# Longhorn scan inside a fused two-layer block: where the first key and query rows are asked for, and how its inputs are finished

### What is the reference?

```python
xz = xn @ in_proj_w.T;  xl, z = split(xz, 2)
xc = silu(conv3(xl) + conv_b)                     # causal, three taps, by channel
dt_in, k, q = split(xc @ x_proj_w.T, [8, 16])     # 8 values each
dtv = dt_in @ dt_head_w.T
def step(S, (x_t, dt_t, k_t, q_t)):
    d = sigmoid(dt_t + dt_b)
    k2 = k_t * k_t
    d = d / (1 + d * sum(k2))
    S = S * (1 - d[:, None] * k2[None]) + (d * x_t)[:, None] * k_t[None]
    return S, S @ q_t + Dp * x_t
h_red = (ys * silu(z)) @ reduce_w.T
```

### What does the change do?

Six things are changed. The inputs' block asks for pair 0's rows only, and SyncE asks for pairs 1 to 3 as the first thing in the scan's block. The inverse of 1 + sum k2 is made chunk by chunk (matmuls of 128 columns) instead of once for 512 columns, and the squares already there are used for k2. The splits run on 24 partitions instead of 120, and the logarithm moves from behind them to between the second and third first parts; the row order of w_x and w_dt lets one copy bring dt, k and q. GpSimd makes the six diagonals of Dp in the inputs' block, which VectorE made in the scan's. The scan's block begins with a one-column sigmoid that depends on no matmul, and builds its first decay before its first dx. The first tile's weights and the convolution's are fetched during layer 0.

```diff
@@ -2102,6 +2102,9 @@
+DECAYS = slice(96, 96 + K3)
...
@@ -2116,7 +2119,7 @@
-def longhorn_inputs(nc, dram, xn, xc, xd, xd_parts, pick, broadcast, beside):
+def longhorn_inputs(nc, dram, ident, xn, xc, xd, xd_parts, pick, broadcast, first, d_diag, d_par, ls_loaded, beside):
...
@@ -2124,14 +2127,14 @@
+        w_first, conv_w, conv_b = first
+        weight = lambda i: w_in[i % 2] if i else w_first
...
-        conv_w, conv_b = s.sb("conv_w", [D, NT, 3]), s.sb("conv_b", [D, NT])
...
-        k_rows = acc[0][0:96]
...
@@ -2142,22 +2145,19 @@
-        S = {n: s.sem(n) for n in ("conv_loaded x_loaded w_a w_b padded xl_ready xl_stored first_tap second_tap third_tap "
+        S = {n: s.sem(n) for n in ("x_loaded w_a w_b padded xl_ready xl_stored first_tap second_tap third_tap "
                                    "xc_ready w_used xd_ready xd_stored cleared sq_done ks_ready log_done den_ready "
-                                   "spread_ready k_stored inv_ready k_ready nk2_ready part1_ready rest_ready part2_ready parts_ready "
+                                   "spread_ready inv_ready k_ready nk2_ready part1_ready rest_ready part2_ready parts_ready "
...
-                for i in range(NT):
-                    if i >= 2:
+                for i in range(1, NT):
+                    if i >= 3:
...
-                    if i == 0:
-                        sp.dma_start(flat(conv_w[:]), dram["lh_conv_w"]).then_inc(S["conv_loaded"], 16)
-                        sp.dma_start(conv_b[:], dram["lh_conv_b"]).then_inc(S["conv_loaded"], 16)
...
@@ -2171,9 +2171,8 @@
-                for p in range(NS // 2):
-                    fetch_keys(sp, broadcast, 0, p)
-                    fetch_queries(sp, broadcast, 0, p)
+                fetch_keys(sp, broadcast, 0, 0)
+                fetch_queries(sp, broadcast, 0, 0)
...
@@ -2182,18 +2181,22 @@
-                pool.memset(xd[:], 0.0).then_inc(S["cleared"], 1)
+                pool.memset(xd_parts[:], 0.0).then_inc(S["cleared"], 1)
...
+                pool.wait_ge(ls_loaded, 16 * 5)
+                for i in range(NT):
+                    nc.gpsimd.tensor_tensor(d_diag[:, i, :], ident[:], d_par[:, i:i + 1].broadcast_to([D, D]), ALU.mult)
...
                 def take_in(i):
-                    pe.wait_ge(w_loaded[i % 2], 16 * (i // 2 + 1))
+                    if i:
+                        pe.wait_ge(w_loaded[i % 2], 16 * ((i + 1) // 2))
...
                             pe.wait_ge(S["xl_stored"], (i - 1) * NCH + c + 1)
-                        mm = nc.tensor.matmul(xl_ps[:, c, :], w_in[i % 2][:], xn[:, c * CH:(c + 1) * CH], start=True,
+                        mm = nc.tensor.matmul(xl_ps[:, c, :], weight(i)[:], xn[:, c * CH:(c + 1) * CH], start=True,
...
@@ -2218,16 +2221,20 @@
-                    nc.tensor.matmul(xl_ps[32 * c:32 * c + 32, 0, :], sum_k[:], sq[:, c * CH:(c + 1) * CH], start=True,
-                                     stop=True, skip_group_check=True).then_inc(S["ks_ready"], 1)
-                pe.wait_ge(S["inv_ready"], 1)
+                    for x in range(NCH):
+                        at = c * CH + x * D
+                        mm = nc.tensor.matmul(xl_ps[32 * x:32 * x + 32, c, 0:D], sum_k[:], sq[:, at:at + D], start=True, stop=True,
+                                              skip_group_check=True)
+                    mm.then_inc(S["ks_ready"], 1)
                 for c in range(NCH):
-                    nc.tensor.matmul(xl_ps[0:XD, c, :], spread[:, c, :], inv[:], start=True,
-                                     stop=True).then_inc(S["spread_ready"], 1)
+                    pe.wait_ge(S["inv_ready"], c + 1)
+                    for x in range(NCH):
+                        mm = nc.tensor.matmul(xl_ps[0:XD, c, x * D:x * D + D], spread[:, x, :], inv[:, c * D:c * D + D],
+                                              start=(x == 0), stop=(x == NCH - 1), skip_group_check=True)
+                    mm.then_inc(S["spread_ready"], 1)
...
-                act.wait_ge(S["conv_loaded"], 32)
...
@@ -2254,22 +2261,24 @@
-                nc.scalar.activation(k_rows[32:32 + K3, :], flat(xd_ps[32:32 + K3]), ACT.Copy).then_inc(S["k_stored"], 1)
-                act.wait_ge(S["cleared"], 1)
-                nc.scalar.activation(xd[64:64 + K3, 0:T], flat(xd_ps[64:64 + K3]), ACT.Copy).then_inc(S["xd_stored"], 1)
-                act.wait_ge(S["xd_stored"], 1)
-                for c in range(NCH):
+                nc.scalar.activation(xd[0:96, :], flat(xd_ps[0:96]), ACT.Copy).then_inc(S["xd_stored"], 1)
...
+                def first_part(c):
...
-                    nc.scalar.activation(part1[:, cols], xd[:, cols], ACT.Copy).then_inc(S["part1_ready"], 1)
+                    nc.scalar.activation(part1[DECAYS, cols], xd[DECAYS, cols], ACT.Copy).then_inc(S["part1_ready"], 1)
...
+                first_part(0)
+                first_part(1)
+                act.wait_ge(S["spread_ready"], NCH)
+                act.wait_ge(S["xd_stored"], 1)
+                nc.scalar.activation(xd[0:NS, :], flat(xl_ps[0:NS]), ACT.Ln).then_inc(S["log_done"], 1)
+                first_part(2)
+                first_part(3)
...
-                    nc.scalar.activation(part2[:, cols], rest[:, cols], ACT.Copy).then_inc(S["part2_ready"], 1)
...
-                nc.scalar.activation(xd[0:2 * NS, 0:T], flat(xl_ps[0:2 * NS]), ACT.Ln).then_inc(S["log_done"], 1)
-                act.wait_ge(S["log_done"], 1)
-                nc.scalar.activation(xd[0:NS, 0:T], flat(xd_ps[0:NS]), ACT.Copy).then_inc(S["xd_stored"], 1)
+                    nc.scalar.activation(part2[DECAYS, cols], rest[DECAYS, cols], ACT.Copy).then_inc(S["part2_ready"], 1)
...
@@ -2289,28 +2298,29 @@
-                    nc.vector.scalar_tensor_tensor(out=rest[:, cols], in0=part1[:, cols], scalar=masks[:, 0:1],
-                                                   in1=xd[:, cols], op0=ALU.mult, op1=ALU.add).then_inc(S["rest_ready"], 1)
+                    nc.vector.scalar_tensor_tensor(out=rest[DECAYS, cols], in0=part1[DECAYS, cols], scalar=masks[DECAYS, 0:1],
+                                                   in1=xd[DECAYS, cols], op0=ALU.mult, op1=ALU.add).then_inc(S["rest_ready"], 1)
...
-                    nc.vector.scalar_tensor_tensor(out=xd_parts[:, cols], in0=part2[:, cols], scalar=masks[:, 1:2],
-                                                   in1=rest[:, cols], op0=ALU.mult, op1=ALU.add).then_inc(S["parts_ready"], 1)
...
-                dve.wait_ge(S["ks_ready"], NCH)
-                nc.vector.tensor_scalar(den[:], xl_ps[:, 0, :], 1.0, None, ALU.add).then_inc(S["den_ready"], 1)
-                dve.wait_ge(S["den_ready"], 1)
-                nc.vector.reciprocal(inv[:], den[:]).then_inc(S["inv_ready"], 1)
-                dve.wait_ge(S["k_stored"], 1)
+                    nc.vector.scalar_tensor_tensor(out=xd_parts[DECAYS, cols], in0=part2[DECAYS, cols], scalar=masks[DECAYS, 1:2],
+                                                   in1=rest[DECAYS, cols], op0=ALU.mult, op1=ALU.add).then_inc(S["parts_ready"], 1)
...
+                for c in range(NCH):
+                    piece = slice(c * D, (c + 1) * D)
+                    dve.wait_ge(S["ks_ready"], c + 1)
+                    nc.vector.tensor_scalar(den[:, piece], xl_ps[:, c, 0:D], 1.0, None, ALU.add).then_inc(S["den_ready"], 1)
+                    dve.wait_ge(S["den_ready"], c + 1)
+                    nc.vector.reciprocal(inv[:, piece], den[:, piece]).then_inc(S["inv_ready"], 1)
+                dve.wait_ge(S["xd_stored"], 1)
...
-                    nc.vector.tensor_tensor(xd[K, cols], k_rows[K, cols], xl_ps[K, c, :], ALU.mult).then_inc(S["k_ready"], 1)
-                    dve.wait_ge(S["k_ready"], c + 1)
-                    nc.vector.scalar_tensor_tensor(out=xd[96:96 + K3, cols], in0=k_rows[K, cols], scalar=-1.0,
-                                                   in1=xd[K, cols], op0=ALU.mult, op1=ALU.mult).then_inc(S["nk2_ready"], 1)
+                    nc.vector.tensor_tensor(xd[K, cols], xd[K, cols], xl_ps[K, c, :], ALU.mult).then_inc(S["k_ready"], 1)
+                    nc.vector.scalar_tensor_tensor(out=xd[DECAYS, cols], in0=sq[K, cols], scalar=-1.0, in1=xl_ps[K, c, :],
+                                                   op0=ALU.mult, op1=ALU.mult).then_inc(S["nk2_ready"], 1)
...
@@ -2341,7 +2351,7 @@
-        d_diag = s.sb("d_diag", [D, NT, D])
+        warm = s.sb("warm", [D, 1])
...
@@ -2387,6 +2397,9 @@
+                for p in range(1, PAIRS_N):
+                    fetch_keys(sp, broadcast, 0, p)
+                    fetch_queries(sp, broadcast, 0, p)
...
@@ -2469,7 +2482,6 @@
-                pe.wait_ge(S["diag"], NT)
...
@@ -2525,6 +2537,7 @@
+                nc.scalar.activation(warm[:], dt_b[:, 0:1], ACT.Sigmoid)
...
@@ -2567,8 +2580,6 @@
-                for i in range(NT):
-                    V.tensor_scalar(d_diag[:, i, :], ident[:], d_par[:, i:i + 1], None, ALU.mult).then_inc(S["diag"], 1)
...
@@ -2614,8 +2625,8 @@
+                make_a(0)
...
```

(21 more changed lines are left out.)

### What did one profiled run look like?

How to read it: one execution, slowest core, us unless ns; L and a number is a source line. 1 busy time by engine, 2 the same in 40 slices (tenths; PEclk the granted TensorE clock), 3 DMA queues, 4 the chain that set the end, 5 groups by cost and what they waited for, 6 DMA issues and landing times. The chain is left out here.

```text
span 1584.1 us, 30498 instructions
## 1 busy us (share of the span) xinstructions
PE 1142.6 (72%) x6820; PEld 711.5 (45%) x6820; DVE 1312.7 (83%) x6998; ACT 678.1 (43%) x1835; POOL 887.4 (56%) x1514
## 2 busy tenths in 40 slices
PE   4679893677777787788777777777777777455553
PEld 2134331232332332335667676767676766233221
DVE  4645564899999999965788888888888886999996
ACT  3622384546445454414433333333333334454531
POOL 1000000799999999953456565656565654444555
PEclk9879997789889898899555555555555556676655
DMA  3035324204103032026100000000000000000000
GB/s 96 7 108 176 94 55 81 39 1 86 21 13 94 0 77 31 1 76 107 14 0 7 7 0 7 0 7 0 7 3 3 7 0 7 2 4 6 6 6 7
DMA packets 89289, 50.01 MB, mean 32 GB/s; under 512 B 58686, under 2 KB 74544, under 8 KB 89008
## 3 DMA queue, kind: packets, MB, share of 16 engines
q1 hardware_dynamic: 89224, 49.35, 13.9%
HBM read 44.61 MB, written 4.46 MB: 31 GB/s over the span
## 5 line engine op out<-in xcount | busy, mean ns | idle before, releaser
L2606 DVE TENSOR_TENSOR_SCAN ls_st<-ls_a,ls_carry,ls_b_ps 128x512 f32<-128x512 f32 x192 | 234.1, 1259 | 7.9 <-ACT ls_a L2519 7.9
L2425 POOL TENSOR_TENSOR ls_qs<-ls_st,l1s_qq 128x1024 f32<-128x1024 f32 x96 | 225.5, 2361 | 17.1 <-PE ls_y_ps L2464 12.4
L2464 PE MATMUL ls_y_ps<-ls_qs,top_ident 128*128 128x512 f32 x384 | 188.2, 639 | 7.7 <-POOL ls_qs L2425 7.7
L1967 ACT ACTIVATE tc_wb<-tc_state_ps 128x34 f32<-128x34 f32 x257 | 51.4, 200 | 323.7 <-PE tc_state_ps L1955 323.0
L2519 ACT ACTIVATE ls_a<-ls_a 128x1024 f32<-128x1024 f32 x96 | 101.1, 1057 | 171.4 <-POOL ls_a L2412 129.5
L2412 POOL TENSOR_TENSOR ls_a<-ls_sig,ls_nk 128x1024 f32<-128x1024 f32 x72 | 169.6, 2357 | 7.0 <-ACT ls_nk L2504 7.0
L1955 PE MATMUL tc_state_ps<-l1t_grad,l1t_up 128*64 128x17 f32 x1024 | 164.1, 268 | 0.0
L1955 PEld LDWEIGHTS tc_state_ps<-l1t_grad,l1t_up 128*64 128x64 f32 x1024 | 153.7, 227 | 0.0
L1943 PE MATMUL tc_p_ps<-tc_wb,l1t_ab 128*64 128x17 f32 x512 | 93.5, 263 | 75.3 <-DVE tc_wb L2043 72.8
L2464 PEld LDWEIGHTS ls_y_ps<-ls_qs,top_ident 128*128 128x128 f32 x384 | 81.0, 213 | 119.9 <-issue 98.0
L1803 POOL COPY l1t_raw<-l1t_kT 128x32 f32 (+1 forms) x65 | 13.7, 211 | 216.1 <-PE tc_state_ps L1955 216.1
(11 more groups left out here) (433 smaller groups left out, 3456.4 us busy)
## 6 DMA issues: line engine op xcount, KB each, us to landing
moe_share<-comb_scratch SPq DMA_DIRECT2D x64, 128.0 KB, 2.8
l1s_kk<-k_scratch SPq DMA_DIRECT2D x32, 256.0 KB, 7.9
l1s_qq<-q_scratch SPq DMA_DIRECT2D x32, 256.0 KB, 9.3
l_moe_w<-in_moe_w SPq DMA_DIRECT2D x34, 192.0 KB, 2.5
turned_scratch<-l1t_token SPq DMA_DIRECT2D x8, 256.0 KB, 3.9
l1t_rows<-turned_scratch SPq DMA_DIRECT2D x8, 256.0 KB, 5.4
emb_ids_i<-in_ids SPq DMA_DIRECT2D x1, 1024.0 KB, 5.0
l1t_raw<-in_cos SPq DMA_DIRECT2D x4, 256.0 KB, 3.4
```

Source lines behind the costliest of these rows:

```text
L2425: nc.gpsimd.tensor_tensor(qs[n % QS][:], st[n % ST][:], qq[:, 2 * p:2 * p + 2, :], ALU.mult).then_inc(S["qs_ready"], 1)
L2464: mm = nc.tensor.matmul(y_ps[:], ident[:], qs[n % QS][:, j, :], start=False, stop=(p == PAIRS_N - 1 and j == 1))
L2606: V.tensor_tensor_scan(st[n % ST][:, j, :], a_[p][:, j, :], b_ps[:, j, :], carry[:, k % NT, 2 * p + j:2 * p + j + 1], ALU.mult, ALU.add).t ...
```

### How long did it take before?

| | |
|---|---|
| median time of 3 runs | 1581.43 us (1581.16 to 1588.03) |
| profiled execution | 1585.9 us, span 1584.1 us |
| busy: VectorE, TensorE, GpSimd, ScalarE | 1312.7, 1142.6, 887.4, 678.1 us |
| VectorE scans (192) | 234.1 us busy, 1259 ns each |
| key rows, query rows | 32 transfers of 256 KB each |

### What did the forecast say?

The engine leaving the inputs' block last, SyncE before the change, was taken to bound that stage. Savings of 11.3 + 1.3 + 3.0 - 0.5 = 15.1 us gave 1566.3 us, range 1560.5 to 1573.

### Faster or slower?

New time over old: 0.9895, so faster.

| | before | after |
|---|---|---|
| median time | 1584.27 us (5 runs; 1583.57 over 18 further runs) | 1566.86 us (5 runs, 1565.22 to 1571.1) |
| profiled span | 1584.1 us | 1563.4 us |
| busy VectorE / TensorE / GpSimd / ScalarE | 1312.7 / 1142.6 / 887.4 / 678.1 us | 1311.1 / 1136.9 / 894.5 / 674.7 us |

The ratio is 0.9895, with a 95% interval of 0.9871 to 0.9919: 1.05% faster, 12.8 to 20.4 us. The time itself lies in the forecast range. The busy times hardly moved; what went is waiting.

The account below looks back on a forecast made before the run.

Parts of the forecast that it names:

- SyncE's issuing: End of the inputs' block: SyncE's row transfers hold the block; moving twelve of sixteen out starts the scan's block 11.3 us earlier.
- The end of the splits: Inputs' block on VectorE: earlier inverse and moved logarithm about cancel, so the splits still end at 266.4 us, ending the block.
- The hidden table load: Start of the scan's block: the early one-column sigmoid hides ScalarE's 1.28 us table load behind the first matmul, saving 1.3 us.
- The late keys: First scans: twelve late transfers keep just ahead, the last pair's keys arriving about when needed; charged 0.5 us.
- The feared case: Scan's start: late rows stall pairs 1, 2 and 3 several us each, moved logarithm delays splits; gain eaten, 1584 us.
- The gain at the start: Start of the inputs: without the weight wait TensorE starts 1.7 us earlier and runs faster; 3.0 us, between 1.7 and 4.5.

### Why the prediction came out, and where its sum was wrong

**The main cause is SyncE's issuing, as forecast; it is worth about half of the gain or somewhat more.** In the kernel before, the block of the inputs could not end until SyncE had issued sixteen row transfers, at some 1.5 us each, from 257.43 to 276.2 us, while VectorE was done at 266.4 and ScalarE at 269.5. The change leaves four of them there, and the stretch from the last square to the scan's block falls from 31.15 to 16.91 us. With the twelve put back alone the changed kernel took 1576.91 us instead of 1566.86; with the twelve moved alone the kernel before took 1576.21 us instead of 1583.57. So the move of the twelve is worth 10.0 us in the changed kernel and 7.4 us in the old one, and the other five changes together 9.3 us with it and 6.7 us without. The forecast said that VectorE's splits would end the block once the queue was out of the way. That holds only together with the moved logarithm: with the move alone ScalarE's logarithm and copy ended it, 3.1 us behind the splits.

The Trainium skill, in DMA: Bandwidth & Descriptors, under Issuing engines are not separate DMA queues, calls a sequencer's time to initiate a DMA usually small relative to the DMA itself. For one transfer this trace agrees: the first five issues took 0.43 us each and the later ones 1.5 us, while the key rows landed 3.7 to 10.3 us behind their issue. But sixteen issues in a row took 18.8 us, and although nobody waited for the late rows, the block did.

**The end of the splits was the term that failed.** The prediction left it where it was, on the ground that the earlier inverse gains about what the logarithm among the splits costs, and so had 11.3 us saved up to the scan's block. Measured from the last square to the start of that block it was 14.2 us; counted from the last square, the splits ended 2.6 us earlier (16.64 us instead of 19.24). With the inverse made whole again, the stretch to the scan's block grew by 3.15 us. With the logarithm put behind the splits again, the splits ended only 0.3 us earlier, and the next block started 0.85 us later. The two were not near equal: in the changed kernel's profile ScalarE's 3.15 us of table load and logarithm ran mostly while it had nothing to do for VectorE, which in that time still made the products of k. Two steps in series on one engine had been priced as if the other engine stood still meanwhile. The splits' narrower form, 24 partitions instead of 120, saved VectorE nothing: four of them took 2.75 us, and 2.73 before.

**The hidden table load was right.** The forecast gave 1.3 us to a one-column sigmoid at the start of the scan's block, which brings ScalarE's table load ahead of the first matmul's end. With all sixteen issues back in the inputs' block, so that no key was late, the first tile reached its fourth pair 20.21 us after the block's start instead of 21.54: 1.3 us. The first real sigmoid, before and after:

```profile
281.74 0.69 ACT L2512 ACTIVATE ls_sig<-ls_gate_ps,l1s_dt_b 128x512 f32<-128x512 f32 x1
```

```profile
263.07 0.69 ACT L2524 ACTIVATE ls_sig<-ls_gate_ps,l1s_dt_b 128x512 f32<-128x512 f32 x1 [0.62 <-PE ls_gate_ps L2457]
```

It stands 3.46 us behind the block's start before and 2.13 after, 1.33 us earlier. No run tells the early sigmoid from the first decay's place ahead of the first dx, but the traces leave little to the latter: in both kernels the first decay starts 0.1 us behind the end of ScalarE's copies of its rows (283.98 and 284.09 us before, 265.31 and 265.44 after). The Trainium skill gives about 1283 ns for such a load (ScalarE: Activation LUTs, What ACT_TABLE_LOAD costs); this trace agrees, with 1.28 us.

**The late keys cost more than forecast.** The forecast charged 0.5 us for rows that come behind their use. In the profile of the changed kernel VectorE waited 1.23 us for the fourth pair's keys, and the first tile reached its fourth pair after 21.56 us, 1.35 more than without late keys: the whole gain of the early sigmoid went here. In the three other profiles with late issues and the early sigmoid that wait was 0.55, 1.59 and 0.22 us, and the same stretch 0.3 to 1.7 us longer than without late keys. The feared case, a stall on each of three pairs, did not come: the second and third pairs' keys were there in time.

**The gain at the start was sized from one profile's slow spell.** The prediction took 3.0 us, because TensorE's first eight passes took 6.68 us behind a wait for weights, and it expected a firmer clock without the wait. With the weights fetched in the block again, TensorE waited 2.85 us and ran those passes in 3.70 us, at a granted clock of 1.00. So the wait does not by itself bring the slow passes: they came in one of four profiles that have it. In the changed kernel's own profile the clock was 1.00 at first and 0.72 between 207 and 213 us, where eight passes, behind 2.26 us without work, took 5.36 us instead of 3.67. The rule in the Trainium skill's TensorE: Matmul & The Clock Gate, under The HAM clock gate, that the clock's monitor runs free and does not start anew with a kernel, would let such spells fall in another place from run to run; that these passes were slow in three of four profiles with early weights and in none of four without may be chance, or may be what the early fetch brings, and no run settles it. At an equal clock the early fetch is worth 50.5 - 48.8 = 1.7 us, by one profile against three, and the timed runs don't show it: 1566.49 us without it, 1566.86 us with it.

**The sum, put right:** 14.2 for the stretch up to the scan's block, 1.3 for the hidden table load, less 1.35 for the late keys, is 14.2 us, to which the start adds up to 1.7: 14 to 16 us, and up to 17 where the keys come less late. The measured gain is 16.7 us between the medians of 1583.57 and 1566.86 us (12.8 to 20.4 by the interval). Part of it has no place in these stretches: with the twelve issues put back, the other five changes gained 6.7 us by the timed runs, where the profiles show 2.8 us in the stretch up to the scan's block and 1.3 us behind it. The forecast's 15.1 was near it because one term 2.9 us too small stood against a start 1.3 us or more too large and a stall 0.85 us too small.

That the measured 1566.86 us lie within 0.6 us of the forecast 1566.3 is luck besides: the 15.1 us were taken from 1581.43 us, the median of three runs, and the kernel before took 1583.57 us over 18 runs, 2.1 us more, while the gain was 1.6 us more than forecast.

The two profiles differ by 20.7 us, which is more than the change: 3.0 of it is the slow spell of the profile before, and 3.4 us arise from the first tile's fourth pair on, in code that the change left as it was. From the first scan to the first carry of the test-time-training chain the three profiles of the kernel before and its variants took 471.2 to 472.9 us and the five of the changed kernel and its variants 468.9 to 471.7 us. The ranges overlap; whether a part of the gain arises there stays open.

### What carries over to other kernels?

Where stages end at a meeting of all engines, look first at the queue engine: a transfer that nobody waits for yet still holds the stage for as long as its issue takes, and it belongs behind the meeting. Having taken away the engine that ends last, read the next tails from the same rows, and size a step that moves to another place by whether its engine was idle there, not by its duration alone. A slow stretch of TensorE in one profile is no property of the code until other profiles have it in the same place; here one place had it in one profile of four, another in three of four.

### What did the runs show of the hardware that was not expected?

- The first five issues of SyncE, of 256 KB each, took about 0.43 us each and the later ones 1.5 us; with 128 KB each, in as many packets, the first seven were quick. The 1.5 us stayed with half the bytes, and the throughput nearly halved (85 GB/s against 155).
- A spell of TensorE at half clock showed in the same block on the first eight passes (one profile, from 195.4 us), on the first projection to dt, k and q (three profiles, 207.5 to 210.5 us) or not at all (four). It cost 3.0 us on the former and 1.7 us on the latter. A wait of 2.8 us ahead of the first passes came with full clock behind it in three of four profiles.
- Operations on VectorE took as long on 24 partitions as on 120 (four of 512 columns: 2.75 and 2.73 us).
